# The first phase of an eight-core attention and FFN layer: V in two column halves, Q/K groups made between the norm tiles, Q/K weights stored by head pair

## What was changed

V is made in two halves of 512 columns: `wv` is loaded as two column halves, the left half of a tile's V is made two turns after its transposes, the right half six turns after. The 12 early Q/K groups are made in threes in turns 9, 12, 15 and 18 of the same loop, each three for one quarter of the rows. V no longer shares PSUM banks with Q/K: it has two of the score banks, and the transposes have two banks instead of four. x has four input buffers instead of three, and its loads no longer wait for `wv`. The sums of w1 are dealt to ScalarE and VectorE alternately, 24 pieces before the attention and 8 in its first 8 units, and the loads of the first seven pieces stand between those of x. The guard is made after all 12 groups. wq and wk are rearranged on the host so that one head pair's weights are a contiguous 512 KB (the loads that convert them leave 256 KB). The loads of head pair 2 are issued ahead of those of wo.

```diff
     LEAD = 24
     NU = NP * NJ
     NG = NP * 8
-    VLAG = 5
-    SA = 12
+
+
+    VLAG = (2, 6)
+    NTURN = NT + VLAG[1]
+    QKT = (9, 12, 15, 18)
+    PRO = [q + ofs for q in range(4) for ofs in (0, 4, 8)]
+
+    def v_turn(t):
+        return [(t - VLAG[ofs], ofs) for ofs in range(2) if 0 <= t - VLAG[ofs] < NT]
+
+    v_seq = [v for t in range(NTURN) for v in v_turn(t)]
+
+    def qk_turn(t):
+        return PRO[3 * QKT.index(t):3 * QKT.index(t) + 3] if t in QKT else []
+
+    def qk_pos(G):
+        return PRO.index(G) if G < len(PRO) else G
+
+
+    def act_sums(k):
+        return k < 32 and (k % 4 != 3 if k < 24 else k % 2 == 0)
+
+    SA = sum(act_sums(k) for k in range(32))
+
+
+    def sum_turn(t):
+        if t < 9:
+            return []
+        if t < 16:
+            return [t - 9]
+        return list(range(7 + 3 * (t - 16), min(10 + 3 * (t - 16), 24)))
...
-    xin = [sb(st1, f"xin_{i}", [128, D], F32) for i in range(3)]
+    xin = [sb(st1, f"xin_{i}", [128, D], F32) for i in range(4)]
...
-    pV = [pQ[0], pQ[1], pO[0], pO[1]]
+    pV = [pS[2], pS[3], pO[0], pO[1]]
...
-    for G in range(LEAD // 2):
-        if G == 10:
-            slots.append(("guard", 0))
+    for G in PRO:
         slots.append(("qk", G))
+    slots.append(("guard", 0))
...
         if r < 2:
-            e.wait_ge(s_vev, 29 + r)
             return
         kind, i = slots[r - 2]
         if kind == "qk":
-            e.wait_ge(s_qe, i + 1)
+            e.wait_ge(s_qe, qk_pos(i) + 1)
...
             x_load(0)
             e.dma_start(out=idenf[:], in_=diden[:, :]).then_inc(s_idf, 16)
-            x_load(1)
-            x_load(2)
-            e.dma_start(out=bvB[:, :], in_=dbv[0:1, :].partition_broadcast(128)).then_inc(s_bv, 16)
+            for t in range(1, 4):
+                x_load(t)
             for dst, src in ((bqs, dbq), (bks, dbk), (cbs, dcb), (cws, dcw), (halves, dhalves)):
                 e.dma_start(out=dst[:], in_=src[:, :]).then_inc(s_small, 16)
-            for t in range(3, NT):
-                if t == 4:
-                    e.wait_ge(s_wv, 32)
+            for t in range(4, NT):
                 x_load(t)
-            for k in range(SA):
+                if t == 5:
+                    e.dma_start(out=bvB[:, :], in_=dbv[0:1, :].partition_broadcast(128)).then_inc(s_bv, 16)
+                if t >= 9:
+                    w_load(t - 9)
+            for k in range(7, 32 + 4):
                 w_load(k)
-            for k in range(SA, 32 + 4):
-                w_load(k)
+
...
                 for q in range(2):
-                    if t >= 2:
-                        e.wait_ge(s_tev, 2 * (t - 2) + q + 1)
+                    if t >= 1:
+                        e.wait_ge(s_tev, 2 * (t - 1) + q + 1)
                     for c in range(4 * q, 4 * q + 4):
-                        ins = e.matmul(pS[2 * (t % 2) + q][:, (c % 4) * 128:(c % 4 + 1) * 128],
+                        ins = e.matmul(pS[q][:, (c % 4) * 128:(c % 4 + 1) * 128],
                                        x1b[t % 2][:, c * 128:(c + 1) * 128], iden[:, :],
                                        start=True, stop=True)
...
-            def v_rows(t):
+            def v_half(t, ofs):
+                r = v_seq.index((t, ofs))
                 e.wait_ge(s_tev, 2 * t + 2)
-                for ofs in range(2):
-                    g = 2 * t + ofs
-                    if g >= 4:
-                        e.wait_ge(s_vev, g - 3)
-                    for ic in range(NC):
-                        ins = e.matmul(pV[g % 4][:, :], B1[ic][:, t * 128:(t + 1) * 128],
-                                       wvs[:, ic * D + ofs * 512:ic * D + (ofs + 1) * 512],
-                                       start=(ic == 0), stop=(ic == NC - 1))
-                    ins.then_inc(s_vmm, 1)
+                if t == 0:
+                    e.wait_ge(s_wv[ofs], 16)
+                if r >= 4:
+                    e.wait_ge(s_vev, r - 3)
+                for ic in range(NC):
+                    ins = e.matmul(pV[r % 4][:, :], B1[ic][:, t * 128:(t + 1) * 128],
+                                   wvs[:, ic * D + ofs * 512:ic * D + (ofs + 1) * 512],
+                                   start=(ic == 0), stop=(ic == NC - 1))
+                ins.then_inc(s_vmm, 1)
...
-                    if i == 0:
-                        e.wait_ge(s_wqk[p % 2], 32 * (p // 2 + 1))
+                    if G == 0:
+                        e.wait_ge(s_wq0, 16)
+                    elif G == 4:
+                        e.wait_ge(s_wk0, 16)
+                    elif G == 8:
+                        e.wait_ge(s_wq1, 16)
+                    elif G == 12:
+                        e.wait_ge(s_wk1, 16)
+                    elif i == 0:
+                        e.wait_ge(s_wqk[p % 2], 32 * (p // 2))
...
-            for t in range(NT + VLAG):
+            e.wait_ge(s_ones, 1)
+            for t in range(NTURN):
                 if t < NT:
                     x_transposes(t)
-                if t == VLAG:
-                    e.wait_ge(s_wv, 32)
-                if t >= VLAG:
-                    v_rows(t - VLAG)
-            e.wait_ge(s_ones, 1)
-            for G in range(LEAD // 2):
-                if G == 10:
-                    guard_sum(0)
-                qk_half(G, 0)
-                qk_half(G, 1)
+                for v in v_turn(t):
+                    v_half(*v)
+                for G in qk_turn(t):
+                    e.wait_ge(s_tev, 8 * (G % 4) + 8)
+                    qk_half(G, 0)
+                    qk_half(G, 1)
+            guard_sum(0)
...
-            for t in range(NT):
-                x_evac(t)
-                if t >= 10:
-                    for k in (2 * t - 20, 2 * t - 19):
-                        e.wait_ge(s_wld[k % 4], 16 * (k // 4 + 1))
-                        if k >= 1:
-                            e.wait_ge(s_wsA, k)
-                        e.activation(out=wjk[:, :], in_=wst[k % 4][:, :], func=AF.Abs,
-                                     accum_out=wsum[:, k:k + 1]).then_inc(s_wsA, 1)
-            e.wait_ge(s_small, 80)
-            for G in range(LEAD // 2):
-                qk_evac(G)
+            def sum_piece(k):
+                done = sum(act_sums(i) for i in range(k))
+                e.wait_ge(s_wld[k % 4], 16 * (k // 4 + 1))
+                if done:
+                    e.wait_ge(s_wsA, done)
+                e.activation(out=wjk[:, :], in_=wst[k % 4][:, :], func=AF.Abs,
+                             accum_out=wsum[:, k:k + 1]).then_inc(s_wsA, 1)
+
+            for t in range(NTURN):
+                if t < NT:
+                    x_evac(t)
+                if t == QKT[0]:
+                    e.wait_ge(s_small, 80)
+                for G in qk_turn(t):
+                    qk_evac(G)
+                for k in sum_turn(t):
+                    if act_sums(k):
+                        sum_piece(k)
...
+                if u < 8 and act_sums(24 + u):
+                    sum_piece(24 + u)
...
-                        e.wait_ge(s_qk, 8 * (p - 2) + 8)
-                    e.dma_start(out=dst[p % 2].ap().rearrange("p (i c) -> p i c", i=NC),
-                                in_=dw[name].rearrange("(i p) c -> p i c", p=128)[:, :, p * 128:(p + 1) * 128]
+                        e.wait_ge(s_qk, 12 if p == 2 else 8 * (p - 2) + 8)
+                    e.dma_start(out=dst[p % 2][:, :], in_=dw[name][p * 128:(p + 1) * 128, :]
                                 ).then_inc(s_wqk[p % 2], 16)
...
-            for i in range(2):
-                e.dma_start(out=wvs.ap().rearrange("p (i c) -> p i c", i=NC)[:, 4 * i:4 * i + 4, :],
-                            in_=dw["wv"].rearrange("(i p) c -> p i c", p=128)[:, 4 * i:4 * i + 4, :]
-                            ).then_inc(s_wv, 16)
+            def wqk_first(name, dst, p, signal):
+                e.dma_start(out=dst[p][:, :], in_=dw[name][p * 128:(p + 1) * 128, :]).then_inc(signal, 16)
+
+            for ofs in range(2):
+                e.dma_start(out=wvs.ap().rearrange("p (i c) -> p i c", i=NC)[:, :, ofs * 512:(ofs + 1) * 512],
+                            in_=dw["wv"].rearrange("(i p) c -> p i c", p=128)[:, :, ofs * 512:(ofs + 1) * 512]
+                            ).then_inc(s_wv[ofs], 16)
             e.wait_ge(s_ones, 1)
             rstd(0)
             rstd(1)
-            e.dma_start(out=mask01[:], in_=dmask[:, :]).then_inc(s_mask, 16)
-            for t in range(2, NT):
+            wqk_first("wq", wqs, 0, s_wq0)
+            rstd(2)
+            wqk_first("wk", wks, 0, s_wk0)
+            rstd(3)
+            wqk_first("wq", wqs, 1, s_wq1)
+            for t in range(4, NT):
                 rstd(t)
-                if t == 2:
-                    wqk_load(0)
-                if t == 4:
-                    wqk_load(1)
+                if t == 8:
+                    e.dma_start(out=mask01[:], in_=dmask[:, :]).then_inc(s_mask, 16)
+                if t == 12:
+                    wqk_first("wk", wks, 1, s_wk1)
...
```

(112 more changed lines are left out.)

## What the kernel has to compute

```
def attn(x):                                  # H = 16 heads, D = 64, WIN = 128
    q, k, v = heads(x @ wq + bq), heads(x @ wk + bk), heads(x @ wv + bv)
    scores = einsum(qb, kb) / sqrt(D)         # a block of 128 queries sees 3 blocks of keys
    probs = softmax(where(abs(col - r - WIN) <= WIN, scores, -inf))
    return (probs @ vb) @ wo + bo
def ffn(x):                                   # act_quant: int8 by row; weight_quant: -1, 0, 1 by mean(|w|)
    h = act_quant(x) @ weight_quant(w1).T     # 1024 -> 4096
    h = silu(depthwise_conv1d(h, conv_w, conv_b))
    return act_quant(h) @ weight_quant(w2).T
x = x + layernorm(attn(layernorm(x)))         # layernorms without gain, eps 1e-5
x = x + layernorm(ffn(layernorm(x)))
```

## The kernel as it stood

| | |
|---|---|
| time, median of 3 runs | 1063.1 us (1061.25 to 1064.79) |
| profiled execution | 1067.96 us, span of its slowest core 1066.3 us (cores 1047.1 to 1066.3) |
| mean granted TensorE clock of the cores | 0.941 to 0.953 |
| busy over the span | PE 86%, DVE 73%, ACT 51%, POOL 13% |
| first V matmul starts | 43.9 us |
| first VectorE sum of w1, last one | start at 120.3 us, at 169.6 us |
| first mask matmul of the attention scores | starts at 154.0 us |
| moved by DMA in the first 150 us | 27.11 MB, mean 181 GB/s |
| PE busy in the first 150 us (sum of the windows) | 91.1 us |
| DMA loads in the first 150 us | x 16 of 512 KB, wv 2 of 1024 KB (as landed), Q/K weights 256 KB each, bias 512 KB, w1 pieces 512 KB each |

### Profiler output for the unedited kernel

The page is one execution under the profiler, slowest core; times in us unless marked ns, Lnnn a source line. Parts: engine busy times, 40 slices in busy tenths (PEclk is TensorE's granted clock), DMA queues, the critical chain, the costliest instruction groups (busy, mean ns, idle before and its releaser), DMA issues.

```text
span 1066.3 us, 20783 instructions; the slowest of 8 cores (1047.1 to 1066.3 us)
## 1 busy us (share of the span) xinstructions
PE 917.1 (86%) x6324; PEld 550.7 (52%) x6324; DVE 783.1 (73%) x1357; ACT 543.6 (51%) x1107; POOL 134.1 (13%) x154
## 2 busy tenths in 40 slices
PE   0497959999999767774497999999999999999986
PEld 0243425555556323331375757758485775848532
DVE  2593568888886476776487959979797997979763
ACT  1216227877889355665474625729083562908300
POOL 2230100000000165655000000000000000000000
PEclk9998969999999889787698999999999999999988
DMA  9859599999972327455562620202021020102021
GB/s 187 156 146 268 105 252 255 247 254 267 253 250 81 134 74 220 157 167 161 205 226 80 218 60 21 81 16 70 15 80 21 22 80 18 63 1 80 2 79 40
DMA packets 74670, 136.33 MB, mean 128 GB/s; under 512 B 38338, under 2 KB 42690, under 8 KB 74564
## 3 DMA queue, kind: packets, MB, share of 16 engines
q1 hardware_dynamic: 55668, 126.52, 37.9%
q0 software_dynamic: 18896, 8.49, 7.0%
HBM read 118.31 MB, written 25.17 MB: 135 GB/s over the span
## 4 chain that ended last, share of the span: by engine, by line
PE 48%; DVE 1%; issue 1%; DVEq 0%; ACT 0%; POOLq 0%; POOL 0%; ACTq 0%
PE pA L1027 22%; PE pM L1064 20%; PE pC L1042 6%; PE pC L1053 0%; DVE apar L1242 0%; DVE Hi L1217 0%; DVE x2re L1187 0%; DVE x4b L1193 0%; DVE H2q L1211 0%; DVE st L1174 0%; PE pC L1048 0%; ACT Hs L1118 0%; PE pC L1049 0%; DVE sxB L1292 0%; DVEq L972 0%
## 5 line engine op out<-in xcount | busy, mean ns | idle before, releaser
L1027 PE MATMUL pA<-x3w,w1r 128*128 128x258 bf16 x2048 | 260.1, 277 | 4.2 <-POOL x3w L1141 4.2
L1064 PE MATMUL pM<-B2all,H2q 128*128 128x512 fp8e4 x1024 | 227.6, 382 | 5.2 <-DVE x4b L1193 5.1
L1027 PEld LDWEIGHTS pA<-x3w,w1r 128*128 128x128 fp8e4 x2048 | 200.3, 98 | 37.5 <-issue 4.4
L1064 PEld LDWEIGHTS pM<-B2all,H2q 128*128 128x128 bf16 x1024 | 100.6, 98 | 125.0 <-issue 9.7
L422 ACT ACTIVATE Ex<-pS,negC 128x384 bf16<-128x384 f32 (+1 forms) x256 | 129.1, 565 | 33.6 <-PE pS L320 33.3
L1105 ACT CAST Ab<-pA 128x258 bf16<-128x258 f32 x256 | 95.0, 374 | 92.9 <-PE pA L1027 82.7
L1242 DVE TENSOR_REDUCE apar<-Hs 128x256 f32<-128x2048 f32 x32 | 117.5, 3670 | 9.0 <-ACT Hs L1118 7.9
L1108 ACT ACTIVATE Hs<-pA,cws 128x256 f32<-128x256 f32 x96 | 46.1, 480 | 109.8 <-DVE Hi L1217 109.8
L1118 ACT ACTIVATE Hs<-pC,cbs,mwc 128x256 f32<-128x256 f32 x160 | 91.6, 573 | 15.5 <-DVE Hi L1217 9.2
L766 PE MATMUL po<-wvs,aT 128*128 128x512 bf16 x256 | 74.2, 442 | 11.9 <-ACT aT L783 11.7
L1042 PE MATMUL pC<-Ab,diag 128*128 128x256 bf16 x480 | 79.2, 273 | 0.9 <-DVE sxB L1292 0.7
(11 more groups left out here) (135 smaller groups left out, 1285.8 us busy)
## 6 DMA issues: line engine op xcount, KB each, us to landing
wst<-w1t SPq DMA_DIRECT2D x64, 512.0 KB, 6.5
wst<-w2t SPq DMA_DIRECT2D x32, 512.0 KB, 5.8
xin<-x SPq DMA_DIRECT2D x16, 512.0 KB, 4.9
xre<-x SPq DMA_DIRECT2D x16, 512.0 KB, 5.2
x2sp<-x2f SPq DMA_DIRECT2D x16, 512.0 KB, 5.7
x2re<-w2t SPq DMA_DIRECT2D x16, 512.0 KB, 5.0
x4b<-w2t SPq DMA_DIRECT2D x16, 512.0 KB, 5.1
x2re<-x2sp SPq DMA_DIRECT2D x16, 512.0 KB, 5.1
```

What stands on the lines that cost most here:

```text
L1027: ins = e.matmul(pA[n % 3][:, 0:258], w1r[:, d * DH + h * 128:d * DH + (h + 1) * 128], x3w[s % 2][:, d * 260 + 1:d * 260 + 259], start=(d ...
L1064: ins = e.matmul(pM[i * 2 + ofs][:, :], H2q[sm % 2][:, h * TS + i * 128:h * TS + (i + 1) * 128], w2r[:, h * D + ofs * 512:h * D + (ofs + 1 ...
```

## Forecast, written ahead of the run

The prediction took handovers, not one engine, to bound the first 154 us, with DMA as the new floor: 154 minus 133 is 21 us, less some 3 us, giving 18 us and 1045 us, range 1036 to 1055.

## Measured

The kernel needs nearly the same time, 0.46% more.

The changed kernel takes 1068.43 us (median of 6 runs, 1067.6 to 1070.44), the kernel before, run beside it, 1064.92 us (6 runs, 1061.25 to 1069.6): ratio 1.0046, 95% interval 1.0025 to 1.0067, so it is slower by about half a per cent. The profiled execution took 1068.44 us, with the slowest core at 1066.8 us.

The account below looks back on a forecast made before the run.

Parts of the forecast that it names:

- V, Q and K would be done earlier: First 154 us: x starts ahead of wv's end, V on half a weight; the 12.9 us wait for x mostly goes.
- the scores would start at 130 to 136 us: End of the first phase: attention scores expected at 130 to 136 us against 154, an estimate from the DMA floor.
- 24.4 MB against 188 to 274 GB/s: DMA floor before the guard: x, wv, Q/K weights, bias and 24 pieces of w1, taking 89 to 130 us.
- some 3 us for stalls behind sums of w1 and for the clock: Deduction from the 21 us gain: w1 sums now ahead of V evictions, and a less kind clock, cost some 3 us.
- the attention is moved forward whole: Attention: stays bound by TensorE and starts earlier as a whole, so the time gained before the scores is kept.
- The microsecond for Q/K weights in larger packets: Attention: larger packets for the Q/K weights may give a microsecond.
- The strongest way to the other side: Before the scores: slow 24 pieces hold up V evictions and guard till about 156 us or later; about 1067 us.
- the later stages: Stages after the attention: expected not to change.

## Review

### Why the prediction was wrong

The prediction was 1045 us, 18 us faster than 1063.1 us; measured were 1068.43 us against 1064.92 us, a kernel slower by 0.46%.

- **That V, Q and K would be done earlier: right.** The V matmuls start at 19.3 instead of 43.9 us, VectorE's wait for x fell from 24.2 to 7.4 us, and the last V matmul starts at 121.6 us with all 12 Q/K groups already made. Before, it started at 116.7 us with all 12 still to come, and these and the guard took until about 154 us.
- **That the scores would start at 130 to 136 us: wrong, and this is the step that failed first.** They start at 151.9 us (154.0 before). The sum put 24.4 MB against 188 to 274 GB/s, and set aside some 3 us for stalls behind sums of w1 and for the clock; the stall alone is 29.5 us. DMA doesn't run at the upper rate from the start on: four buffers of w1 wait for their turn in the engines' lists, and the DMA share is 0.04 from 90 to 100 us and 0.43 from 110 to 120 us. Over the first 150 us DMA moved 27.7 MB at 185 GB/s, below even the lower rate. And the bytes left out wo (2.1 MB as landed) and the Q/K weights of head pair 2 (0.5 MB), which are issued at 122.5 and 117.3 us, into the middle of the last pieces.
- **That the attention is moved forward whole: wrong too.** It holds the mean of |w1| at its unit 12, which needs all 32 pieces, and the sum of the prediction stopped at 24. Where the scores were brought forward by 27 us, to 124.9 us, the mean and the end of the attention (352.6 us against 350.0) did not move forward at all.
- **Main cause of the outcome.** The phase is bound by when the 32 pieces of w1 get through DMA beside wo, up to the mean at unit 12 of the attention, and not by TensorE. The change does not speed that up: in the first 150 us DMA moved 27.1 MB before and 27.7 MB after, VectorE's last sum of w1 starts at 169.6 and 166.8 us, and the mean is made at 174.4 and 173.3 us. With only the order mended (pieces 16 to 31 summed inside the attention) the scores started at 124.9 us, 27 us earlier, and the mean still came at 174.2 us, ratio 1.0020 (0.9994 to 1.0047). With the mean moved to unit 24 as well, the ratio was 0.9899 (0.9862 to 0.9936); with the mean moved and the order left, 1.0067 (1.0035 to 1.0100). So what the change freed on TensorE was spent as a 29.5 us wait ahead of the attention. The kernel before was not run with a later mean, so what the change adds to that gain is open.
- **How the wait is made.** In both VectorE's and ScalarE's lists sums of w1 stand ahead of what the attention needs: the last three V evictions and the first exponentials. With VectorE's two sums put behind the evictions, the first scores started at 125.2 us, but the third unit's waited 21.4 us for ScalarE instead, and the mean came at 174.0 us. The wait of 29.5 us fell to 20.1 with wo loaded after the mean, to 20.8 with a quarter of w1's bytes, and to 11.7 with both; what makes up those 11.7 us was not separated. Loading wo after the mean did not pay: the attention ended 11 us later, ratio 1.0061.
- **Why the kernel before did no worse.** It made its 12 Q/K groups after the last V tile, just when wo loads; they need nothing from DMA and covered that load. The change moved them ahead and left it bare: from 120 to 150 us TensorE is busy 18.3 us before and 2.1 us after, while DMA moves 211 and 212 GB/s. This reading is argued from the traces; no run moved the groups back. With w1's loads cut to a quarter in both, the kernels cannot be told apart: 0.9936 (0.9901 to 0.9971) after, 0.9938 (0.9914 to 0.9962) before. So the change earned nothing even with this part of the supply eased, where 8 to 14 us had been forecast; wo was still in the way, with a wait of 20.8 us.
- **Small terms.** The microsecond for Q/K weights in larger packets does not show: from unit 12 to the end of the attention is 176.3 us before and 176.7 us after on the slowest cores. The strongest way to the other side named in the prediction (late pieces hold up V evictions and guard till about 156 us, 1067 us) is what happened, with the scores at 151.9 us and 1068.43 us; it had been given a chance of 0.04.
- **What stays open** is why it is slower by half a per cent instead of equal. A part: from the first scores to the first value matmul it is 5.7 us before and 7.4 us after (mean of the 8 cores), where ScalarE now sums four pieces. In the mean of the 8 cores of the two profiled executions the attention ends 1.1 us later and the span 4.1 us later (1055.7 and 1059.8 us); the 3 us in the later stages, whose code is the same, were not traced to a cause.

### What to carry to other kernels

Before filling an engine's idle time, find the next thing that all paths must meet, here a mean that needs 16.8 MB, and ask whether it comes earlier; if not, the idle time only moves. Work that needs no DMA can cover a large load, as the 12 Q/K groups covered wo here, so moving it ahead can cost as much as it brings. An operation that waits for DMA should stand in an engine's list behind everything that has its data already, on every engine at once, and its deadline should move with it.

### What the runs showed of the hardware

Loads from different issuers held each other up. From 120 to 152 us, with wo loading (issued by GpSimd), the w1 pieces (issued by SyncE) took 12.9 us to land in the median; with wo moved behind the mean, they took 5.7 us in the same stretch, and 14.2 us from 166 to 190 us, where wo then loaded. The Trainium skill says so too, in "DMA: Bandwidth & Descriptors", section "Issuing engines are not separate DMA queues": all issuers' transfers run on the same 16 DMA engines and interleave. The trace agrees.

Here a load was moved without being made cheaper: wo loaded after the mean brought the mean 7 us forward, and the attention ended 11 us later (361.0 against 350.0 us).

The wait shows in the clock: in the idle stretch from 130 to 150 us the granted clock was 0.50, the 1.2 GHz level, and in the 10 us after it 0.72, still partly there while the first units ran. The kernel before, whose TensorE was idle for 11.7 us of that stretch in shorter waits, had 0.71 and then 0.73, so the first units were no better off there.

```profile
150.00:160.00 10.00, 8.42 (x44) 3.53 (x45) 3.82 (x8) 6.64 (x14) 0.00 (x0) 0.72 0.93 277
```
